# A four-layer megakernel on one core: the last batch's experts and second layer in two halves of 256 queries, gather units of eight heads, and a new written-out order

## The chip, the cores and the metric

The program runs on one core of one Trainium2 chip. The metric is the time of one execution on the device in microseconds (us). Before the change the median of three runs is 822.5 us (820.88 to 830.18). TensorE is called PE, VectorE DVE, ScalarE ACT, GpSimd POOL and SyncE SP.

## The reference, cut to what matters

x has 4 batches of 512 queries and 128 features. Four residual steps follow each other: a cross attention, a mixture of experts, a second attention that gathers a few positions, and one selected linear layer.

```python
x = x + tanh(g_xattn[0]) * L0_xattn(layernorm(x), ctx_1024, mask, ...)   # 16 heads of 8, 154 keys
x = x + tanh(g_ffn[0])   * L0_ffn(layernorm(x), ...)                     # router, 8 experts + 1 shared, hidden 512
x = x + tanh(g_xattn[1]) * L1_xattn(ctx_1024, ctx_1024, layernorm(x), ...)
x = x + tanh(g_ffn[1])   * L1_ffn(layernorm(x), ...)                     # one of 8 matrices

# L0_ffn: every expert is computed for every query and weighted
out = silu(xf @ Ws1 + bs1) @ Ws2 + bs2
for e in range(8):
    h = silu(xf @ We1[e] + be1[e]) @ We2[e] + be2[e]
    out = out + sum(tg * (ti == e), axis=-1)[:, None] * h

# L1_xattn: each query and head has 5 taps; each reads K and V at two neighbouring rows
loc_x = mod(ref + off + loc, sign_lens);  ix = ...;  i0 = floor(ix);  i1 = i0 + 1
sk = 0.5 * (w0 * gather(Kh, i0) + w1 * gather(Kh, i1))
sv = 0.5 * (w0 * gather(Vh, i0) + w1 * gather(Vh, i1))
attn = softmax(sum(Qh * sk) / sqrt(8), over the 5 taps);  ctx = sum(attn * sv)
```

## The kernel before, in words

All work is cut into pieces. Each piece has a name of the form KIND.batch.numbers, and the string `ORDER` (L57) lists all of them once, in one order. Every engine's program walks the same list and emits its own part of each piece, so the order of instructions on each engine is written by hand in that string, and semaphores alone couple the engines. A batch is 512 queries, that is 4 tiles of 128.

- **A0 to A5** are the first attention. A0a normalizes, A0b makes queries and sends them through a scratch tensor, A1.b.t finds the maxima of tile t (PE L822 and L825, DVE L1241), A2 sends them out and back by DMA, A3.b.f.u computes scores and exponentials, A4a/A4b turn the context, A5a/A5b project and add it.
- **F0a, F0b, F0c, F0g, F0h, F0d, F0e** are norm, transposes and router of the experts. F1.b.e.c is chunk c of expert e: the up product into one of two UP banks (three f16 matmuls of 512 columns, L914), silu on ACT (L662), and a quarter of the down product of expert e-1 (L751) into one of two DOWN banks. With chunk 0 of expert e DVE weighs expert e-2 into acc (L1069, L1071). F2 adds acc to x (L1328).
- **G0a to G0e** prepare the second attention: norm, transposes, the query products (L719 to L727), the tap positions on DVE (L1334 to L1362), their transposes (G0d), and their way through `scratch_positions` (SP L473) into the one-hot source buffers (SP L389, L401). **G1.b.u** is a gather unit: DVE compares positions with row numbers (L1055, and for each fifth unit L1053), PE multiplies the one-hot matrix with the table of keys and values (32 matmuls of 32 columns in L950, 8 of 128 in L955), ACT copies the values (L689), DVE multiplies the keys with the query (L1375), and after five units reduces (L1380). A unit covers 4 heads, 1 tap and 4 tiles, so a batch has 20 units. RING has two banks, and the one-hot buffer four slots: SP loads unit u+3 when PE has finished unit u-1.
- **G2a, G2b, G2c** are softmax over the taps and the weighted sum, all at once for batches 0 to 2, and for batch 3 in four quads of four heads (L1388 to L1417). **G3a to G3d** are output projection, norm and last layer of batches 0 to 2, **Z0 to Z3** the same for batch 3, in two halves of two tiles. **T**, **W** and **S** prepare tables and weights.

The transposes and small products share one bank, MISC: each use waits until the one before it has been read. The norm waits for a reciprocal root on POOL (L516). Batch 3 has buffers of its own within QAf, so that its G0 can overlap with batch 2. The order of the end of batch 3 before is:

```python
F1.3.9.0-3 F2.3 G1.2.15-16 G0a.3 G1.2.17 G0b.3 G1.2.18 G0c.3 G1.2.19 G2a.2.0 G2b.2.0 G0d.3 G2c.2.0-3 G0e.3
G1.3.0-3 G3a.2 G1.3.4 G2a.3.0 G3b.2 G1.3.5 G2b.3.0 G1.3.6 G2c.3.0 G1.3.7 G3c.2 G1.3.8-9 ... G2c.3.3 Z0.0-1
```

## Time and profile before

| | us |
|---|---|
| median of 3 runs | 822.5 |
| the three runs | 820.88, 822.5, 830.18 |
| span of the profiled execution, first to last instruction | 827.5 |
| PE busy | 594.3 |
| DVE busy | 488.1 |
| ACT busy | 244.6 |
| POOL busy | 42.7 |

The profiled execution has no second clock beside its span: the span is 5 us above the median of the runs and inside their range, so sums below are made in the span, and the difference that they give is put onto the median. In a timeline row stand start, duration, engine, line, operation, tiles and shapes, and in brackets the idle time of the engine ahead of it with what ended it. Rows of several instructions (x4) give the stretch they fill together.

### The profile page before, as it was taken

Reading aid. Unit: us, or ns where it says so; the run is one execution under the profiler, and the core shown is the slowest. Engines: PE = TensorE matmul, PEld = TensorE weight load, DVE = VectorE, ACT = ScalarE, POOL = GpSimd, SP = SyncE. Lnnn points to the kernel's source line nnn. Section 1 sums busy time; section 2 is a strip of 40 time slices with the busy share of each in tenths; the row PEclk is TensorE's granted clock in tenths of the full one; section 3 lists DMA queues with packets and bytes.
Section 4 is the critical chain, followed back from the end, with each engine's and each line's share of the span. In section 5 each row is a group of like instructions: output and inputs, shape, how many; then the busy total and the mean of one; then the engine's idle time right before and its main releaser. Section 6 shows DMA issues by size and latency. Waiting matters only on the chain.

```text
span 827.5 us, 14660 instructions
## 1 busy us (share of the span) xinstructions
PE 594.3 (72%) x6038; PEld 419.1 (51%) x6038; DVE 488.1 (59%) x1173; ACT 244.6 (30%) x421; POOL 42.7 (5%) x52
## 2 busy tenths in 40 slices
PE   2265766979997799677677697988769997406553
PEld 1133222744575588643355486853438887405542
DVE  5757445471146626689256455787355565688775
ACT  0010442305554233105343232315245332201110
POOL 1700000000002000000002000000000000000000
PEclk9967795999999899799888798999979999757655
DMA  3591000400000467600000669300003693058430
GB/s 92 131 248 31 20 2 0 69 1 13 1 1 1 73 190 243 211 1 6 15 7 3 136 208 263 108 6 1 13 0 94 193 248 115 1 159 251 114 135 13
DMA packets 40233, 70.71 MB, mean 85 GB/s; under 512 B 9739, under 2 KB 26492, under 8 KB 39964
## 3 DMA queue, kind: packets, MB, share of 16 engines
q1 hardware_dynamic: 30676, 63.64, 27.8%
q10 hardware_dynamic: 9492, 6.14, 2.6%
q8 instruction: 48, 0.79, 0.4%
q14 instruction: 17, 0.14, 0.1%
HBM read 65.82 MB, written 3.95 MB: 84 GB/s over the span
## 4 chain that ended last, share of the span: by engine, by line
PE 49%; DVE 27%; DMA 9%; issue 6%; ACT 5%; SPq 2%; POOL 1%; POOLq 0%; DVEq 0%; ACTq 0%
PE DOWN L751 12%; PE UP L914 9%; PE RING L950 5%; PE RING L955 3%; DMA OHA<-scratch_positions 3%; DVE nmax L1241 3%; PE MISC L716 2%; PE MISC L725 2%; DVE xn L1026 2%; PE RING L822 2%; DVE OHA L1055 2%; DVE dots L1380 1%; DVE GV L1442 1%; DMA OHA<-scratch_q_parts 1%; PE SUM L738 1%
## 5 line engine op out<-in xcount | busy, mean ns | idle before, releaser
L751 PEld LDWEIGHTS DOWN<-W,hT 128*128 128x128 f32 x1152 | 153.7, 196 | 22.0 <-issue 2.9
L751 PE MATMUL DOWN<-W,hT 128*128 128x128 f32 x1152 | 154.3, 279 | 0.2 <-ACT hT L662 0.2
L662 ACT ACTIVATE hT<-UP,b 128x512 f32<-128x512 f32 x144 | 98.5, 688 | 157.0 <-PE UP L914 156.5
L914 PE MATMUL UP<-xnTf,W 128*128 128x512 f16 x432 | 124.7, 404 | 5.0 <-ACT hT L662 4.6
L950 PE MATMUL RING<-TAB,OHA 128*128 128x32 f16 x2560 | 78.5, 180 | 55.7 <-DVE OHA L1055 34.6
L950 PEld LDWEIGHTS RING<-TAB,OHA 128*128 128x128 f16 x2560 | 74.3, 98 | 63.3 <-DVE OHA L1055 40.8
L689 ACT ACTIVATE GV<-RING 128x256 f32<-128x256 f32 x80 | 30.9, 386 | 150.5 <-PE RING L955 150.5
L1071 DVE SCALAR_TENSOR_TENSOR acc<-DOWN,W,acc 128x128 f32<-128x128 f32 x128 | 36.0, 344 | 59.9 <-PE DOWN L751 53.2
L1055 DVE TENSOR_SCALAR OHA<-OHA,cst 128x2048 f16<-128x2048 bf16 x80 | 59.5, 748 | 13.3 <-DMA OHA<-scratch_positions 12.7
L1241 DVE TENSOR_REDUCE nmax<-RING 128x3 f32<-128x462 f32 (+1 forms) x96 | 53.8, 585 | 15.2 <-PE RING L825 11.2
L914 PEld LDWEIGHTS UP<-xnTf,W 128*128 128x128 f16 x432 | 42.5, 103 | 37.1 <-issue 9.8
L955 PE MATMUL RING<-TAB,OHA 128*128 128x128 f16 x640 | 57.8, 244 | 0.0
L1375 DVE TENSOR_TENSOR prod<-RING,Qx 128x256 f32<-128x256 f32 x60 | 25.4, 423 | 54.0 <-ACT GV L689 53.7
L516 POOL TENSOR_TENSOR rstd<-ve,mhalf 128x4 f32<-128x4 f32 x15 | 15.1, 1009 | 714.3 <-DVE ve L1023 714.3
L955 PEld LDWEIGHTS RING<-TAB,OHA 128*128 128x128 f16 x640 | 43.6, 109 | 0.0
L627 ACT ACTIVATE PT<-RING 128x512 f32<-128x512 f32 x54 | 30.9, 601 | 32.4 <-PE SUM L738 15.6
L716 PE MATMUL MISC<-cst,xn 128*128 128x128 f32 x60 | 12.7, 350 | 36.5 <-DVE xn L1026 36.5
L822 PE MATMUL RING<-mb,identb 128*128 128x462 bf16 (+1 forms) x72 | 27.2, 377 | 14.6 <-DVE nmax L1241 12.2
L1026 DVE TENSOR_SCALAR xn<-X,mv,rstd 128x128 f32<-128x128 f32 x60 | 23.0, 559 | 17.0 <-POOL rstd L516 17.0
L847 PE MATMUL RING<-mbM,identb 128*128 128x512 bf16 x48 | 19.9, 415 | 13.8 <-DMA QAf<-scratch_max_parts 7.9
L716 PEld LDWEIGHTS MISC<-cst,xn 128*128 128x128 f32 x60 | 8.7, 176 | 40.4 <-DVE xn L1026 28.0
L1269 DVE RECIPROCAL rden<-MISC 128x16 f32<-128x16 f32 x16 | 4.1, 258 | 40.9 <-PE MISC L864 40.9
(321 smaller groups left out, 801.1 us busy)
## 6 DMA issues: line engine op xcount, KB each, us to landing
OHA<-scratch_positions SPq DMA_DIRECT2D x80, 512.0 KB, 5.6
OHA<-scratch_tail_positions SPq DMA_DIRECT2D x48, 160.0 KB, 4.8
OHA<-scratch_positions SPq DMA_DIRECT2D x16, 160.0 KB, 3.9
hT<-in_w ACTq DMA_DIRECT2D x3, 768.0 KB, 6.6
W<-in_w ACTq DMA_DIRECT2D x3, 768.0 KB
scratch_q_parts<-qs SPq DMA_DIRECT2D x4, 384.0 KB, 2.5
QAf<-scratch_q_parts SPq DMA_DIRECT2D x3, 384.0 KB
X<-in_x ACTq DMA_DIRECT2D x4, 256.0 KB, 4.8
```

Source lines behind the costliest of these rows:

```text
L627: act.activation(PTs[i % PS], RING[:, i % 2, :], ACT.Exp).then_inc(p_ready, 1)
L662: act.activation(hT[:, i % HS, :], UP[:, i % 2, :], ACT.Silu, bias=b1[:, e, c:c + 1], scale=1.0 / W1SCALE).then_inc(h_ready, 1)
L716: last = pe.transpose(MISC[0:width, t * 128:(t + 1) * 128], src[:, t, :], ident)
L751: last = pe.matmul(DOWN[:, n % 2, t * 128:(t + 1) * 128], hT[:, (k + c) % HS, t * 128:(t + 1) * 128], W2[:, e, c, :], start=(c == 0), stop ...
L822: pe.matmul(o, identb[:], mb[:, t, :].unsqueeze(1).broadcast_to((128, n, S2)), start=True, stop=False)
L914: last = pe.matmul(UP[:, i % 2, :], W1[:, pw, e, c * 128:(c + 1) * 128], xnTf[:, b % 2, px], start=(n == 0), stop=(n == 2))
L950: pe.matmul(o[:, t, j, :], OHM[:, i % RINGS, j, t * 128:(t + 1) * 128], TAB[:, b, 0, part, quad * NQ + j, :], start=((j, t, part) == (0, 0 ...
L955: last = pe.matmul(o[:, t], OHR[:, (b * NQ + quad) % 2, n, t * 128:(t + 1) * 128], TAB[:, b, 1, part, quad * NQ:(quad + 1) * NQ, :], start ...
L1026: last = dve.tensor_scalar(xn[:, t, :], X[:, b, t, :], mv[:, t, 0:1], rstd[:, t:t + 1], ALU.subtract, ALU.mult)
L1055: dve.tensor_scalar(OHM[:, i % RINGS], JBM[:, i % RINGS], cst[:, C_K0:C_K0 + 1], None, ALU.is_equal).then_inc(oh_ready, 1)
L1071: last = dve.scalar_tensor_tensor(out=acc[:, t, :], in0=o, scalar=W9[:, b % 2, t, e:e + 1], in1=acc[:, t, :], op0=ALU.mult, op1=ALU.add)
L1241: dve.tensor_reduce(nmax[:, h:h + n, t], RING[:, i % 2, 0:n * S2].rearrange("p (h k) -> p h k", h=n), AX.X, ALU.max, negate=True).then_inc ...
```

## The change

The items of the work from F0 on are no longer the four batches but five: batches 0, 1 and 2 whole, and batch 3 as item 3 (tiles 0 and 1) and item 4 (tiles 2 and 3). An item of two tiles has expert pieces of 256 columns, and its down products stand in every second chunk only. Its gather units take 8 heads of one tap over 2 tiles, so each of the two items has 10 units, in two groups of five, with as many matmuls and elements in a unit as before. A load of a unit is 8 rows of 512 bytes for each partition where it was 4 rows that lie together, and the loads of a group's tail rows are 8 DMAs of 80 KB where they were 4 of 160 KB. Z is now item 4 alone, one tile in each half, and item 3 goes through G3. Three semaphores become several (`k0_out`, `kparts_in[b]`, `qa_in[b]`), with the same waits. The whole of `ORDER` is new.

```diff
+ITEMS = ((0, 0, 4), (1, 0, 4), (2, 0, 4), (3, 0, 2), (3, 2, 2))
 ORDER = """
-    K.0 A0a.0 A0b.0 P.0 K.1 V.0 A1.0.0-1 T.0.0 T.3.0 A1.0.2 T.1.0 T.0.1 A1.0.3 T.3.1 S.0 A2.0 T.1.1 S.1-2
+    K.0 A0a.0 A0b.0 P.0 K.1 V.0 A1.0.0-3 T.0.0 T.3.0 T.1.0 T.0.1 T.3.1 S.0 A2.0 T.1.1 T.2.0 S.1-2 A3.0.0.0-4
...
+    G1.2.17 F0b.4 G1.2.18 F1.4.0.0 F0c.4 G0a.3 F0g.4 G1.2.19 G0b.3 F1.4.0.1-2 G0c.3 F1.4.0.3 F1.4.1.0-3 F0h.4
...
+            def of_item(i):
+
+                b, t0, nt = ITEMS[i]
+                return b, slice(t0, t0 + nt), nt, nt * 128, slice(t0 * 128, (t0 + nt) * 128), NQ * NT // nt
...
+                row = u % NK * H + u // NK * hu
+                sp.dma_start(unit_view(JBM, n), dj[b, row:row + hu, cols].partition_broadcast(128)
+                             ).then_inc(jb_in[n % RINGS], 16)
...
+                for j in range(hu):
+                    sp.dma_start(tail_view(JBR, k)[32 * (j % 4):32 * (j % 4) + 32, j // 4],
+                                 rows[hu * g + j, :, cols].partition_broadcast(32)).then_inc(jbr_in[k % 2], 16)
...
-                            last = pe.matmul(UP[:, i % 2, :], W1[:, pw, e, c * 128:(c + 1) * 128],
-                                             xnTf[:, b % 2, px], start=(n == 0), stop=(n == 2))
+                            last = pe.matmul(UP[:, i % 2, 0:wide], W1[:, pw, e, c * 128:(c + 1) * 128],
+                                             xnTf[:, b % 2, px, 0:wide], start=(n == 0), stop=(n == 2))
...
-                    if e >= 1:
-                        down(b, e - 1, c)
+                    if e >= 1 and c * nt % NC == 0:
+                        down(b, e - 1, c * nt // NC)
...
-                    for j in range(NQ):
-                        for t in range(NT):
+                    for j in range(hu):
+                        for t in range(nt):
```

First place, PE near the start: the end of the maxima of batch 0 (RING) and the tables of batches 0 and 3 (MISC). Before:

```order
25 L822 MATMUL RING<-mb0,identb 128x308
26 L825 MATMUL RING<-KA0,QAf 128x154 x2
27 L822 MATMUL RING<-mb0,identb 128x308
28 L825 MATMUL RING<-KA0,QAf 128x154 x2
29 L791 MATMUL MISC<-bparts,pickT 128x256
30 L792 MATMUL MISC<-acc,GV 128x256
```

After:

```order
49 L888 MATMUL RING<-mb0,identb 128x308
50 L891 MATMUL RING<-KA0,QAf 128x154 x2
51 L888 MATMUL RING<-mb0,identb 128x308
52 L891 MATMUL RING<-KA0,QAf 128x154 x2
53 L857 MATMUL MISC<-bparts,pickT 128x256
54 L858 MATMUL MISC<-acc,GV 128x256
```

The tables, which wait for a load, stood after the maxima of the second tile (rows 5 to 28); now the maxima of all four tiles (rows 5 to 52) come first.

Second place, DVE where the last experts end: acc is weighed for the last time, x gets it, and the norm for the gather begins. Before:

```order
L1071 SCALAR_TENSOR_TENSOR acc<-DOWN,W,acc 128x128 x8
L1328 SCALAR_TENSOR_TENSOR X<-acc,tg,X 128x512
L1055 TENSOR_SCALAR OHA<-OHA,cst 128x2048
L1375 TENSOR_TENSOR prod<-RING,Qx 128x256
L1055 TENSOR_SCALAR OHA<-OHA,cst 128x2048
L1375 TENSOR_TENSOR prod<-RING,Qx 128x256
L1018 BN_STATS st<-X 128x6 x4
L1021 BN_AGGR mv<-st 128x2 x4
L1023 TENSOR_SCALAR ve<-mv 128x4
L1026 TENSOR_SCALAR xn<-X,mv,rstd 128x128 x4
L1055 TENSOR_SCALAR OHA<-OHA,cst 128x2048
```

After, for item 4:

```order
L1143 SCALAR_TENSOR_TENSOR acc<-DOWN,W,acc 128x128 x2
L1410 SCALAR_TENSOR_TENSOR X<-acc,tg,X 128x256
L1091 BN_STATS st<-X 128x6 x2
L1094 BN_AGGR mv<-st 128x2 x2
L1096 TENSOR_SCALAR ve<-mv 128x2
L1099 TENSOR_SCALAR xn<-X,mv,rstd 128x128 x2
L1417 TENSOR_TENSOR QAf<-MISC,cst 128x160
L1422 TENSOR_TENSOR QAf<-QAf,cst 128x160
```

Gather units of batch 2 stood between the steps of batch 3's preparation; between those of item 4's preparation nothing stands.

Third place, PE, the preparation of the last gather. Before, for batch 3, from the transposes of the norm to the offsets:

```order
L716 MATMUL MISC<-cst,xn 128x128 x4
L950 MATMUL RING<-TAB,OHA 128x32 x32
L955 MATMUL RING<-TAB,OHA 128x128 x8
L722 MATMUL MISC<-bparts,pick 128x512
L725 MATMUL MISC<-WqT,QAf 128x128 x4
L927 MATMUL MISC<-QAf,WqT 128x512
L950 MATMUL RING<-TAB,OHA 128x32 x32
L955 MATMUL RING<-TAB,OHA 128x128 x8
L722 MATMUL MISC<-bparts,pick 128x320
L725 MATMUL MISC<-WoffT,QAf 128x80 x4
L950 MATMUL RING<-TAB,OHA 128x32 x32
```

After, from the output projection of item 3 to the first unit of item 4:

```order
L791 MATMUL MISC<-WoT,QAf 128x128 x2
L817 MATMUL DOWN<-W,hT 128x128 x4
L782 MATMUL MISC<-cst,xn 128x128 x4
L788 MATMUL MISC<-bparts,pick 128x256
L791 MATMUL MISC<-WqT,QAf 128x128 x2
L995 MATMUL MISC<-QAf,WqT 128x256
L788 MATMUL MISC<-bparts,pick 128x160
L791 MATMUL MISC<-WoffT,QAf 128x80 x2
L782 MATMUL MISC<-cst,QAf 80x128 x2
L788 MATMUL MISC<-bparts,pick 128x512
L791 MATMUL MISC<-Wsel,QpT 128x128 x4
L1021 MATMUL RING<-TAB,OHA 128x32 x32
```

The gather units between the steps are gone. Now the ten units of item 3 lie ahead of this stretch, among the last expert pieces.

## Rows read from the trace of the kernel before

**Rows 1.** The page, busy time of an engine

```profile
PE 594.3 (72%) x6038; PEld 419.1 (51%) x6038; DVE 488.1 (59%) x1173; ACT 244.6 (30%) x421; POOL 42.7 (5%) x52
```

**Rows 2.** Stretches: length, busy us of PE, PEld, DVE, ACT, POOL, clock, DMA, GB/s

```profile
475.00:600.00 125.00, 105.96 (x1325) 76.44 (x1323) 76.98 (x149) 40.38 (x73) 1.01 (x1) 0.97 0.34 102
610.00:647.00 37.00, 34.47 (x227) 25.96 (x226) 19.63 (x69) 21.31 (x33) 1.01 (x1) 0.96 0.28 83
647.00:697.00 50.00, 48.71 (x847) 43.72 (x846) 28.41 (x58) 16.98 (x32) 0.00 (x0) 1.00 0.67 197
697.00:743.00 46.00, 11.95 (x197) 10.06 (x195) 35.21 (x62) 6.66 (x14) 1.01 (x1) 0.66 0.27 76
743.00:808.00 65.00, 37.86 (x826) 34.28 (x826) 48.85 (x100) 9.72 (x25) 1.01 (x1) 0.63 0.55 165
```

**Rows 3.** Timeline, PE, up products of two neighbouring expert pieces

```profile
642.56 0.81 PE L914 MATMUL UP<-xnTf,W 128*128 128x512 f16 x3
...
644.10 0.81 PE L914 MATMUL UP<-xnTf,W 128*128 128x512 f16 x3
```

**Rows 4.** Timeline, waits ahead of the last batch: PE, PE, PE and DVE

```profile
52.72 0.40 PE L791 MATMUL MISC<-bparts,pickT 96*128 96x256 bf16 x1 [3.91 <-DMA acc<-in_wvT]
...
168.66 0.37 PE L822 MATMUL RING<-OHA,identb 128*128 128x462 bf16 x1 [2.73 <-DMA OHA<-scratch_q_parts]
...
465.36 1.08 PE L716 MATMUL MISC<-cst,pos 128*80 128x128 f32 x4 [6.76 <-DVE pos L1357]
...
588.97 0.75 DVE L1035 SCALAR_TENSOR_TENSOR X<-MISC,tg,X 128x512 f32<-128x512 f32 x1 [3.00 <-PE MISC L725]
```

**Rows 5.** Groups by line and shape: busy us, mean ns

```profile
L1055 DVE TENSOR_SCALAR OHA<-OHA,cst 128x2048 f16<-128x2048 bf16 x80 | 59.5, 748 | 13.3 <-DMA OHA<-scratch_positions 12.7
...
L662 ACT ACT_TABLE_LOAD x8 | 10.3, 1283 | 0.1
```

**Rows 6.** Timeline, ACT, a table load and what follows

```profile
610.50 1.28 ACT L662 ACT_TABLE_LOAD   x1
611.79 1.37 ACT L662 ACTIVATE hT<-UP,b 128x512 f32<-128x512 f32 x2
```

**Rows 7.** Timeline, DVE, from the softmax of batch 2 to the last reduction

```profile
723.80 0.83 DVE L1423 TENSOR_TENSOR dots<-dots,wts 128x640 f32<-128x640 f32 x1
...
741.33 0.88 DVE L1053 TENSOR_SCALAR OHA<-OHA,cst 128x2560 f16<-128x2560 bf16 x1
...
745.43 0.43 DVE L1375 TENSOR_TENSOR prod<-RING,QAf 128x256 f32<-128x256 f32 x1 [1.89 <-ACT GV L689]
...
806.75 1.49 DVE L1380 TENSOR_REDUCE dots<-prod 128x160 f32<-128x1280 f32 x1
```

**Rows 8.** Timeline, preparation of batch 3 (G0b to G0e): PE, DVE, SP

```profile
707.59 0.63 PE L722 MATMUL MISC<-bparts,pick 96*128 96x512 bf16 x1
...
710.72 1.12 PE L927 MATMUL MISC<-QAf,WqT 128*128 128x512 f32 x2 [1.36 <-ACT QAf L668]
...
714.65 0.49 DVE L1339 TENSOR_TENSOR QAf<-QAf,cst 128x320 f32<-128x320 f32 x1
...
720.30 0.48 DVE L1357 TENSOR_SCALAR QAf<-QAf 128x320 f32<-128x320 f32 x1
...
727.74 0.32 SPq L473 DMA_DIRECT2D scratch_positions<-jT  x1
...
729.40 1.77 SPq L401 DMA_DIRECT2D OHA<-scratch_positions  x4
```

**Rows 9.** Timeline, a norm of two tiles in the last step

```profile
817.69 0.49 DVE L1478 BATCH_NORM_STATS2 st<-X 128x6 f32<-128x128 f32 x2
...
819.97 0.60 DVE L1487 TENSOR_SCALAR xn<-X,mv,rstd 128x128 f32<-128x128 f32 x2
```

**Rows 10.** DMA issues: KB each, median us to landing

```profile
OHA<-scratch_positions SPq DMA_DIRECT2D x80, 512.0 KB, 5.6
...
GV<-in_w SPq DMA_DIRECT2D x1, 512.0 KB, 7.6
```

More of the change, by code:

```diff
@@ L224, in build, with groups @@
-        wtss = [wts[:]] * (B - 1) + [own[3].rearrange("p (n w) -> p n w", w=2)]
+        def of_item(i):
+            b, t0, nt = ITEMS[i]
+            return b, slice(t0, t0 + nt), nt, nt * 128, slice(t0 * 128, (t0 + nt) * 128), NQ * NT // nt
+        def groups(i):
+            return H // of_item(i)[5]
+        lone = [i for i in range(NI) if ITEMS[i][0] == SPLIT]
+        QpTs, Qxs, Qcs, poss, wtss, GVs, dotss, sms = ([] for _ in range(8))
+        GVf = GV[:].rearrange("p n t c -> p (n t c)")
@@ L314, in build @@
         qa_clear = sem("qa_clear")
-        qa_in = sem("qa_in")
+        qa_in = [sem(f"qa_in_{b}") for b in range(B)]
         sa_ready = sem("sa_ready")
@@ L677, in _ @@
                     act.wait_ge(misc_ready, m + 1)
-                    act.activation(jT[:], MISC[0:HN, :], ACT.Identity).then_inc(jT_ready, 1)
+                    act.activation(jTs[b], MISC[0:HN, 0:of_item(b)[3]], ACT.Identity).then_inc(jT_ready, 1)
                     act.wait_ge(jT_ready, b + 1)
@@ L877, in _ @@
                     pe.wait_ge(xn_ready, norm_at["F0a", b] + 1)
-                    transposes(m, xn)
+                    transposes(m, xn, of_item(b)[2])
                 elif kind == "F0b":
+                    wide = of_item(b)[3]
                     take_misc(m)
-                    pe.matmul(MISC[0:32, :], Wr1[:], xnT[:], start=True, stop=True).then_inc(misc_ready, 1)
+                    pe.matmul(MISC[0:32, 0:wide], Wr1[:], xnT[:, 0:wide], start=True, stop=True).then_inc(misc_ready, 1)
                 elif kind == "F0c":
                     take_misc(m)
-                    for t in range(NT):
+                    for t in range(of_item(b)[2]):
                         last = pe.matmul(MISC[:, t * 8:(t + 1) * 8], r1[:, t * 128:(t + 1) * 128], Wr2[:],
@@ L1065, in weigh @@
                     dve.wait_ge(down_free, n)
-                for t in range(NT):
+                for t in range(of_item(b)[2]):
                     o = DOWN[:, n % 2, t * 128:(t + 1) * 128]
@@ L1212, in _ @@
                             dve.wait_ge(ld_x, 16 * (B - 1))
-                    norm(b, (kind, b))
+                    nb, tiles, nt = (b, slice(0, NT), NT) if kind == "A0a" else of_item(b)[0:3]
+                    norm(nb, tiles.start, nt, (kind, b))
                 elif kind == "A0b":
```

522 lines of the change are left out of this document (290 added, 232 removed).

## The prediction

> **What bounds the kernel now.** I read the page's busy times first, then stretches of the span, and then the timeline where the stretches show idle time. No engine is full over the whole span: PE is busy for 72% of it, DVE for 59% [rows 1]. The reader should see in the stretches that the bound changes. From 475 to 600 us PE is busy for 85% and DVE for 62%. From 610 to 647, the first half of batch 3's experts, PE is at 93%; from 647 to 697, experts mixed with gather units of batch 2, at 97% beside a DVE at 57%. From 697 to 743 the experts are used up: PE is at 26%, and DVE at 77% works alone on the last products, the preparation of batch 3 and the softmax of batch 2. From 743 to 808, the gather of batch 3, PE is at 58% and DVE at 75% [rows 2]. So the last 130 us are a chain in which DVE and the round trip of a gather unit (one-hot on DVE, matmuls, copy on ACT, product on DVE) set the pace, and PE has 61 us of idle time in 697 to 808 (111 less 11.95 and 37.86) that no expert is there to fill. The change holds back half of batch 3's experts to lie beside DVE's work there, and pays with a second preparation.
>
> A full expert piece comes every 1.54 us (644.10 less 642.56) [rows 3]; one of 256 columns I put at half, 0.77.
>
> **The change part by part.** I cut the kernel at five instructions that both versions have, and estimate each stretch. The terms are rounded to 1 us.
>
> (1) Start to the first up product of batch 3 (609.7 us before). The work is the same and its order is new. What can go are waits. The tables after the second tile's maxima wait 3.91 for a load; now 24 groups of maxima, which need nothing of it, stand ahead, so I take 3.9. The first maxima of batch 1 wait 2.73 for a load that now has more expert pieces ahead of it: 2.7. The transposes of the positions wait 6.76 for DVE's 14 steps, in batch 1 and its like in batch 0 and 2; more expert pieces stand there, and I take half of one wait in each of two batches, 6. The addition at 588.97 waits 3.00 for a product whose bank MISC is also used by the second layer of batch 1; that step (G3d) moves behind the last context piece, and I take 3.0 and 1 for its own product, in batches 2 and 3: 8 [rows 4]. Together 20.6. Against them stand four of the eight more table loads that the new list gives ACT, as silu and exp alternate more often, of 1.28 each [rows 5], half of them with PE waiting: 2.6. Sum −18. The ends: all four kinds of waits are replaced by the next late thing and only the two loads and one addition are won, less all table loads (−8); or both of every kind are won fully (−27). I take the middle, as most of these waits are of PE in stretches where it is the bound.
>
> (2) First up product of batch 3 to the first unit of batch 2: 609.7 to 647.2, 37.5. PE is at 93%, with 20 full pieces (30.8). Now there are 24 or 25 half pieces (19) and the same preparation of batch 2, whose chain on DVE, MISC and the positions' way through DRAM I put at 34, as PE no longer hides in front of it. −4 (−7 to 0).
>
> (3) First unit of batch 2 to its last reduction: 647.2 to 723.8, 76.6. Before, PE had 20 pieces (28) and 20 units at 1.57 (31). Now 15 half pieces (10) and 17 units (27) stand ahead of the end, 37 us of PE, which I put at 41, as PE was at 97% only where it had more than DVE. Then come three units, the norms for the experts of item 4 and the gather of item 3 and the router's steps on DVE: 16.6. Together 57.6, −19 (−24 to −12).
>
> (4) To the first product of item 3's gather: 723.80 to 745.43, 21.6 before [rows 7]. DVE alone sets this: the softmax and weighted sum of batch 2, 17.5 (723.80 to 741.33), and the restart of the units, 4.1 (741.33 to 745.43). Added are the positions of item 3 (5.2), the router's last step (0.6) and the weighing of six or seven half experts (3.8 at 0.57 each); the experts themselves, 33 half pieces or 25 us, lie beside it on PE. +10 (+7 to +14).
>
> (5) To the end: 745.43 to 827.5, 82.1. Twenty units with their softmax quads stay, with the same number of elements. Added:
> - The preparation of item 4 for its gather, with nothing beside it. A two-tile norm 2.9 [rows 9], transposes 0.9; the queries with their copies 3.3 (for four tiles they stood from 707.59 to 711.84, a unit's matmuls among them); the offsets 1.0 and 14 steps on DVE 4.2 (four tiles: 6.1, from 714.65 to 720.78); transposes and copy 0.9; the write to DRAM 2.0 (727.74 to 729.40, and its issue); eight tail loads at 0.44, 3.5 (four took 1.77) [rows 8]; the landing of the last, 4.5, between the shortest seen and the unit's median of 5.6 [rows 10]; the restart, 4.1, less one round of 2.1 that the break spares (61.3 from first product to last reduction less the quads of softmax gives 2.1 for a unit) [rows 7]. Sum 25.2.
> - Output projection, norm and their copies for item 3, ahead of it: 2.9, 0.5 and 2.9, 6.3.
> - The weighing of the last half experts and F2: 2.7.
> - The last step has one tile in each half where it had two: −3.
> Sum +31 (+24 to +40).
>
> −18 −4 −19 +10 +31 = 0. The span stays at 827.5, and the median at 822.5; I say 822.
>
> How much rests on cover: the preparation of item 4 costs its full 25 because the list puts nothing beside it. PE falls idle in it, and the granted clock, 0.63 to 0.66 on average where PE was at 26% and 58% and 1.00 where it was at 97% [rows 2], will be low when the units start again. Queued behind the wait for item 4's positions are, on SP, the store of item 2, and all loads of units; nobody else waits for that store.
>
> The table loads as a rule: a load took 1.28 us, and the next activation starts 0.01 us behind it (610.50 and 1.28, then 611.79) [rows 6], so that the eight more that the list of the change has (27 where there were 19, all functions together) are 10.3 us of ACT. In the Trainium skill, ScalarE: Activation LUTs, What ACT_TABLE_LOAD costs, a switch of tables costs a drain of about the same size besides the load; by that, as an estimate, the eight would be 21 us. By the row ACT, at 30% busy, hides most of either.
>
> **The rivals.**
>
> *Faster: the stretches with experts beside DVE's work fill both engines.* Take (1) at −25, and (3) and (4) as one: their work on PE is 37 + 5 + 25 = 67 us and on DVE about 75 (28.4 and 35.2 from 647 to 743, and 12 for what is added). Where both had work, their shares summed to 154 to 156% (97 and 57; and 147 from 475 to 600) [rows 2]; (67 + 75)/1.56 = 91, or 89 as put above, so nothing is added here; but if DVE reaches 90% it is 83, −6. With −7 in (1) and 3 of the weighing hidden, the sum is −16: 806. For it: DVE's idle time in 743 to 808 is all due to round trips, which experts in between would fill. Against it: in 475 to 600, with experts at hand, the sum was no better than 147.
>
> *Slower: the loads of the units become the bound.* A unit's load has the same 512 KB, but in pieces of 512 bytes where a partition's rows lay together in 4 KB, eight times as many. With the long pieces the DMA share was 0.55 at 165 GB/s and 0.67 at 197 [rows 2]. The nearest row of short pieces, a load of 512 KB of weights, landed in 7.6 where a unit's median is 5.6 [rows 10]. If the rate is held at the 197 GB/s seen, a unit with its share of tails (640 KB) takes 3.3 us, which is more than the 2.1 of a round; over the 14 of 20 units whose loads aren't ahead, that is 1.2 each, +17: 839. It decides from a landing of over 6.3 us (three rounds, as three loads are ahead). For it: the rows of 7.6 and the shares. Against it: the weights' load shared its time with other loads, and the 20 units' bytes (13.1 MB) over the 65 us of the gather need 200 GB/s, which was had at a share of 0.67.
>
> In the Trainium skill, DMA: Bandwidth & Descriptors, Specifications, the line rate asks for pieces of at least 512 bytes; by this rule the halves cost nothing, and the rival would be void.
>
> *Slower too: the new order wins nothing early.* If (1) is 0, because each wait that goes is followed by the next one of its size, the sum is +18: 840. For it: PE is at 85% there, so most of the span is its work. Against: the four waits are named, and two are loads with free work at hand.
>
> **How the numbers follow.** Forecast, within 1% of the median (what a measurement of this kernel can tell from no change): 0.37. Faster by over 1%, by the first rival or by (5) at its low end: 0.35. Slower by over 1%: 0.28, of which the loads 0.16 and the early order 0.12. The ends of the sum are wide apart, since each of five terms carries 5 us or more; in quadrature (9, 3, 6, 4, 8) they give 14. The likeliest case has 814 to 831 for itself; the range for 8 in 10 is 802 to 842.
>
> **What would show it.** In the changed kernel's profile: (1) the first up product with 256 columns of batch 3 starts near 592; if at 601 or later, the early waits were replaced. (2) and (3): first unit of batch 2 near 625, its last reduction near 683. (4): the first product of item 3 near 714. (5): between the last addition of the experts into x and the first matmul of item 4's gather lie some 23 us with PE nearly idle; if under 18, the chain was priced too high. The loads of 8 x 512 bytes land in under 6.3 us, or one-hot steps on DVE wait for DMA and the slower rival holds. ACT has 27 table loads, with little waiting for it. The sum of PE's and DVE's shares from 625 to 745 above 165% would show the faster rival. The forecast is wrong as a whole if the time leaves 814 to 831, and by its reasons if two terms miss by more than their ends and cancel.

## The result: slower, 841.8 us beside 825.2

The changed kernel took 841.82 us (median of 4 runs, 836.01 to 849.12) beside 825.2 for the kernel before (4 runs, 820.88 to 830.18: the three named above and one of 827.91). The ratio is 1.0165, with a 95% interval of 1.0091 to 1.0239: slower, by 0.9 to 2.4%. A few executions come out slower at a lower granted clock whatever the kernel (here the one of 849.12; later one of 956.12 in down_odd8 and one of 859.47 in inter_odd8), and the ratios, though not the medians, leave such ones out. The forecast was 822 and no change; the time is inside the range (802 to 842) at its very end. The profiled execution of the changed kernel was the slowest of its four, so I read a second one of the same program, after_rep below (839.72, span 837.9), wherever lengths are compared.

In the changed kernel L982, L817, L728, L755, L1127, L1460 and L1465 are what L914, L751, L662, L689, L1055, L1375 and L1380 were. The page of its first profile:

```profile
PE 619.7 (73%) x6146; PEld 438.1 (52%) x6154; DVE 496.2 (59%) x1223; ACT 261.6 (31%) x475; POOL 45.5 (5%) x55
...
L1127 DVE TENSOR_SCALAR OHA<-OHA,cst 128x2048 f16<-128x2048 bf16 x80 | 59.7, 747 | 21.1 <-DMA OHA<-scratch_positions 20.6
```

DVE's and ACT's busy times rose by 8.1 and 17.0 us, PE's by 25.4 (20.7 in after_rep) [rows 1]; DVE's wait for positions rose from 12.7 to 20.6 us (18.4 in after_rep) [rows 5]. The stretches say where the time is lost. Columns as in [rows 2]; kernel after_rep, cut at the marks explained below:

```profile
592.40:631.00 38.60, 31.87 (x233) 26.90 (x234) 17.31 (x57) 16.95 (x36) 0.90 (x1) 0.81 0.33 90
631.00:688.70 57.70, 43.03 (x870) 38.66 (x868) 37.56 (x87) 16.20 (x40) 2.02 (x2) 0.82 0.57 173
688.70:722.70 34.00, 30.49 (x266) 25.70 (x265) 28.34 (x56) 19.29 (x39) 0.00 (x0) 0.95 0.41 100
722.70:750.60 27.90, 18.87 (x408) 17.40 (x406) 22.87 (x53) 7.71 (x17) 1.01 (x1) 0.93 0.42 119
750.60:793.00 42.40, 13.43 (x98) 9.94 (x99) 18.26 (x53) 3.32 (x9) 2.02 (x2) 0.54 0.20 55
793.00:822.50 29.50, 14.86 (x356) 13.50 (x351) 18.52 (x35) 3.62 (x10) 0.00 (x0) 0.73 0.67 158
645.00:665.00 20.00, 14.71 (x347) 13.33 (x345) 11.91 (x23) 3.55 (x9) 0.00 (x0) 0.83 0.95 276
```

The reader should see three things. From 688.7 to 722.7, where the held-back experts lie beside the softmax of batch 2, PE is busy for 90% and DVE for 83%: this part of the change works as meant. From 750.6 to 793.0, the preparation of item 4, PE is at 32% and DVE at 43% for 42 us. And from 645 to 665, in the middle of batch 2's units, the DMA engines are at 95%.

To compare all kernels I use marks that every trace has: the first silu of batch 3, ACT's copy of batch 2's first unit, the end of batch 2's last reduction, the first product of batch 3 (or item 3), the end of the last reduction of item 3, the first product of item 4, the last reduction. Stretch (1) to (5) are those of the prediction, but that its first two cuts, a product and a unit's start on PE (609.7 and 647.2), lie 2.1 and 1.5 us ahead of the first two marks here (611.8 and 648.7). Each length is the difference of two starts or ends in the timeline of its own profile:

| kernel | (1) | (2) | (3) | (4) | (5) | of (5): item 3, to item 4, item 4, end | span |
|---|---|---|---|---|---|---|---|
| before | 611.8 | 36.9 | 75.1 | 21.7 | 82.1 | | 827.5 |
| predicted | -18 | -4 | -19 | +10 | +31 | | 827.5 |
| after_rep | 592.4 | 38.7 | 57.6 | 34.0 | 115.2 | 27.9, 42.5, 29.4, 15.5 | 837.9 |
| difference | -19.4 | +1.8 | -17.5 | +12.3 | +33.1 | | +10.4 |
| changed, first profile | 600.2 | 37.6 | 59.8 | 34.0 | 115.7 | 27.5, 43.0, 29.6, 15.5 | 847.3 |
| late_new | 607.1 | 37.2 | 59.4 | 34.0 | 115.5 | 27.6, 43.3, 29.0, 15.5 | 853.2 |
| early_new | 603.3 | 38.0 | 76.0 | 21.7 | 80.9 | | 819.8 |
| early_new2 | 600.3 | 37.0 | 75.2 | 21.7 | 80.7 | | 814.8 |
| start_new | 606.3 | 37.2 | 75.3 | 21.7 | 82.2 | | 822.6 |
| maxima_first | 609.5 | 36.9 | 75.1 | 21.7 | 81.8 | | 824.9 |
| long_rows | 592.9 | 37.5 | 59.1 | 32.6 | 114.5 | 27.9, 42.9, 28.2, 15.5 | 836.5 |
| sp_clear | 592.8 | 36.8 | 59.8 | 34.0 | 114.9 | 27.8, 43.3, 28.4, 15.5 | 838.4 |
| tails_later | 592.9 | 38.7 | 57.8 | 34.0 | 115.7 | 27.7, 43.1, 29.3, 15.5 | 839.0 |
| early_loads | 592.7 | 37.6 | 60.5 | 34.0 | 105.9 | 27.8, 34.1, 28.5, 15.5 | 830.7 |
| down_odd | 596.1 | 34.3 | 58.0 | 34.6 | 118.2 | 28.2, 45.7, 28.8, 15.5 | 841.2 |
| down_odd8 | 591.7 | 35.0 | 61.1 | 34.6 | 116.4 | 28.9, 43.1, 28.8, 15.5 | 838.8 |
| interleave | 590.5 | 38.7 | 59.9 | 32.7 | 108.8 | 42.8, 22.3, 28.2, 15.5 | 830.6 |
| inter_odd8 | 593.5 | 34.3 | 58.7 | 34.6 | 108.8 | 43.3, 22.3, 27.8, 15.5 | 830.0 |
| three | 601.9 | 35.2 | 62.1 | 34.6 | 101.7 | 43.2, 19.9, 23.2, 15.5 | 835.6 |
| half_after | 599.4 | 37.5 | 56.1 | 34.0 | 114.8 | 27.5, 42.8, 28.9, 15.5 | 841.8 |
| half_odd8 | 588.8 | 34.2 | 55.7 | 36.2 | 116.3 | 29.0, 42.9, 28.8, 15.5 | 831.1 |
| half_before | 608.5 | 36.7 | 75.0 | 21.7 | 81.9 | | 823.8 |

Stretch (1) varies by 11 us between kernels that are the same up to there (588.8 to 600.2, and 601.9 in three, whose profiled run was the slowest of ten). The others repeat within about 2 us, (3) within 3. So an edit is judged by its stretch, and the time of the whole by its ratio to the kernel before, which ran beside each group of runs on the same chip; the groups ran on five chips, so medians of different groups compare less well.

### The profile page after: what moved, and what is told of

Same layout as the page of the kernel before. It is cut to its first block, busy times and chain, and to the rows that moved or that the text cites. A ratio compares the mean times of both kernels' runs of the same rounds, so it can differ in the third digit from the quotient of the medians.

```text
span 847.3 us, 15087 instructions
## 1 busy us (share of the span) xinstructions
PE 619.7 (73%) x6146; PEld 438.1 (52%) x6154; DVE 496.2 (59%) x1223; ACT 261.6 (31%) x475; POOL 45.5 (5%) x55
## 4 chain that ended last, share of the span: by engine, by line
PE 47%; DVE 23%; ACT 6%; DMA 6%; issue 4%; SPq 3%; POOL 2%; POOLq 0%; ACTq 0%; DVEq 0%
PE DOWN L817 12%; PE UP L982 9%; DMA OHA<-scratch_positions 5%; PE RING L1021 4%; DVE nmax L1315 3%; PE RING L1028 3%; PE MISC L791 2%; PE MISC L782 2%; DVE xn L1099 2%; POOL rstd L576 2%; DVE OHA L1127 2%; SPq L459 2%; PE SUM L804 2%; PE SUM L803 1%; DVE dots L1465 1%
## 5 line engine op out<-in xcount | busy, mean ns | idle before, releaser
L817 PEld LDWEIGHTS DOWN<-W,hT 128*128 128x128 f32 x1152 | 156.5, 202 | 28.6 <-ACT hT L728 11.6
L817 PE MATMUL DOWN<-W,hT 128*128 128x128 f32 x1152 | 162.7, 288 | 5.8 <-ACT hT L728 4.8
L728 ACT ACTIVATE hT<-UP,b 128x512 f32<-128x512 f32 (+1 forms) x180 | 105.1, 601 | 158.4 <-PE UP L982 158.1
L982 PE MATMUL UP<-xnTf,W 128*128 128x512 f16 (+1 forms) x540 | 131.9, 369 | 3.2 <-ACT hT L728 2.9
L1021 PEld LDWEIGHTS RING<-TAB,OHA 128*128 128x128 f16 x2560 | 73.6, 98 | 52.3 <-DVE OHA L1127 39.5
L755 ACT ACTIVATE GV<-RING 128x256 f32<-128x256 f32 x80 | 30.7, 384 | 142.7 <-PE RING L1028 142.7
L982 PEld LDWEIGHTS UP<-xnTf,W 128*128 128x128 f16 x540 | 54.6, 106 | 37.0 <-issue 11.8
L1127 DVE TENSOR_SCALAR OHA<-OHA,cst 128x2048 f16<-128x2048 bf16 x80 | 59.7, 747 | 21.1 <-DMA OHA<-scratch_positions 20.6
L576 POOL TENSOR_TENSOR rstd<-ve,mhalf 128x4 f32<-128x4 f32 x18 | 18.2, 1009 | 718.8 <-DVE ve L1096 718.8
L1028 PE MATMUL RING<-TAB,OHA 128*128 128x128 f16 x640 | 55.3, 237 | 0.0
L1460 DVE TENSOR_TENSOR prod<-RING,Qx 128x256 f32<-128x256 f32 x60 | 25.3, 422 | 46.2 <-ACT GV L755 45.8
L782 PE MATMUL MISC<-cst,xn 128*128 128x128 f32 x62 | 14.1, 360 | 42.5 <-DVE xn L1099 42.5
L1028 PEld LDWEIGHTS RING<-TAB,OHA 128*128 128x128 f16 x640 | 41.8, 106 | 0.0
L687 ACT ACTIVATE PT<-RING 128x512 f32<-128x512 f32 x54 | 30.6, 598 | 20.1 <-PE SUM L804 11.2
L888 PE MATMUL RING<-mb,identb 128*128 128x462 bf16 (+1 forms) x72 | 26.2, 365 | 10.1 <-DVE nmax L1315 8.2
L891 PE MATMUL RING<-KA,QAf 128*128 128x154 bf16 x192 | 26.0, 239 | 0.0
```

The costliest lines, as they stand in the source:

```text
L576: pool.tensor_tensor(rstd[:], ve[:], mhalf[:], ALU.pow).then_inc(rstd_ready, 1)
L728: act.activation(hT[:, i % HS, 0:wide], UP[:, i % 2, 0:wide], ACT.Silu, bias=b1[:, e, c:c + 1], scale=1.0 / W1SCALE).then_inc(h_ready, 1)
L755: act.activation(of_group(GVs[b][:, n], g, 16 * of_item(b)[5]).rearrange("p t (m d) -> p t m d", d=DK), gathered(i, 1), ACT.Identity).then ...
L782: last = pe.transpose(MISC[0:width, t * 128:(t + 1) * 128], src[:, t, :], ident)
L817: last = pe.matmul(DOWN[:, n % 2, t * 128:(t + 1) * 128], hT[:, (k + c) % HS, t * 128:(t + 1) * 128], W2[:, e, c, :], start=(c == 0), stop ...
L982: last = pe.matmul(UP[:, i % 2, 0:wide], W1[:, pw, e, c * 128:(c + 1) * 128], xnTf[:, b % 2, px, 0:wide], start=(n == 0), stop=(n == 2))
```

## The experiments

**The changed kernel again (after_rep).** No edit.

> The changed kernel once more, for a second profile and an interval. If the loss of 13 to 20 us is its own, it comes out at 836 to 843 us beside 821 to 828 for the kernel before, and the five stretches keep their lengths to within 2 us each; if the profiled execution was merely a disturbed one with a low clock, the stretches that were longer than predicted (first part 598 us, second 37.5) come out 5 us shorter each.

839.63 us (839.14 to 840.08), ratio 1.0154 (1.0117 to 1.0191). The loss is the change's own. The first stretch was 7.8 us shorter than in the first profile, the second 1.1 longer: of the two lengths that looked too long by the prediction, the first was that execution's, the second wasn't.

**Early order alone (early_new), late part alone (late_new).** Whole batches with the new order up to `F0c.3`; halves with the old order up to there.

```diff
-ITEMS = ((0, 0, 4), (1, 0, 4), (2, 0, 4), (3, 0, 2), (3, 2, 2))
+ITEMS = ((0, 0, 4), (1, 0, 4), (2, 0, 4), (3, 0, 4))
```

> New order up to the first expert piece of batch 3, and from there the whole batch 3 in the old order and the old units of 4 heads. Theory A (the early order gains what the profile shows, 12 us, and the end loses): 811 us, 12 below before. Rival B (the early gain is bought with a lower clock or given back where the old end begins): within 3 us of before, 820 to 826.

> Old order up to the first expert piece of batch 3, and from there the halves in the new order. Theory A (the parts add up): 12 us above the changed kernel, 852 us or so, 28 above before. Rival B (early order and end aren't independent): the changed kernel's own 841 us or less.

early_new took 817.24 us beside 826.69, ratio 0.9883 (0.9828 to 0.9938); late_new 855.7, ratio 1.0351 (1.0316 to 1.0385). So the written-out order wins 9.5 us, between the two expectations, and the halves lose 29 under the old beginning, as expected of parts that add up. They don't quite add up (19.5, measured 13), and why stays open: the difference lies mostly in stretch (1), which varies by more than that. The split has a share in stretch (1) too, since in the halves the norm, transposes and router in front of the first expert are of two tiles. From the start of that norm to the first silu it is 10.7 us in after_rep (581.72 to 592.38) and 15.5 in early_new2, with the same order (584.85 to 600.30); under the old order it is 8.4 in late_new (598.70 to 607.12) and 12.2 before (599.55 to 611.79). So 4 to 5 us of stretch (1)'s 19.4 are the split's, not the order's.

**The early order once more (early_new2).**

> The same kernel as early_new (whole batches, new order up to the first experts of batch 3), for a tighter interval. Theory: 9 us below before, ratio 0.989; in its first part (to the first silu of batch 3) 603 us, where the changed kernel has 592 to 593, as its norm, router and transposes there are of four tiles. Rival (the 0.988 was chance): ratio 0.995 or more, as start_new's 0.993 would allow.

815.55 us (6 runs, 812.74 to 822.79) beside 828.37, ratio 0.9859 (0.9815 to 0.9902). This is faster than the kernel before, by 1.0 to 1.9%, and than the changed one.

**Where the early gain is made (start_new, maxima_first).** Whole batches; the new order only up to `F0c.0`, and the old order with one move:

```diff
-    K.0 A0a.0 A0b.0 P.0 K.1 V.0 A1.0.0-1 T.0.0 T.3.0 A1.0.2 T.1.0 T.0.1 A1.0.3 T.3.1
...
+    K.0 A0a.0 A0b.0 P.0 K.1 V.0 A1.0.0-3 T.0.0 T.3.0 T.1.0 T.0.1 T.3.1
...
```

> Whole batches; the new order only up to the first experts of batch 0 (some 130 us), then the old order. In the traces so far the first silu of batch 0 ends at 131 to 132 in every kernel with the new order and at 140.6 with the old one, and what lies behind adds only 0 to 10 us. Theory A (the early gain is made there): 9 us below before, 818, as early_new. Rival B (the later moves, G3d behind the last context piece, make it): within 3 us of before.

> Whole batches and the old order with one move: the maxima of all four tiles of batch 0 ahead of the tables. My prediction's price for it: 3.9 us, the wait for the load (823). Rival (the tables then lie beside DVE's and ACT's work of the attention, and the whole 9 us come from this move): 818.

start_new 822.2 beside 827.98, ratio 0.9927 (0.9899 to 0.9954); maxima_first 826.62, ratio 0.9974 (0.9951 to 0.9996). The one move is worth 2 us, the first 130 us together 6, and what lies behind them in early_new another 4 to 6 by the ratios. Neither pure theory held: the gain is spread. The predicted 3.9 for the move was too much, since the tables' own waits for DVE go on behind it.

What start_new has beyond maxima_first shows in the PE row that starts the scores of batch 0, the first that reads the maxima back from DRAM. The kernel before, maxima_first, start_new:

```profile
88.16 0.61 PE L847 MATMUL RING<-mbM,identb 128*128 128x512 bf16 x1 [5.10 <-DMA QAf<-scratch_max_parts]
```

```profile
85.70 0.61 PE L911 MATMUL RING<-mbM,identb 128*128 128x512 bf16 x1 [4.55 <-DMA QAf<-scratch_max_parts]
```

```profile
82.88 0.61 PE L911 MATMUL RING<-mbM,identb 128*128 128x512 bf16 x1 [0.16 <-DMA QAf<-scratch_max_parts]
```

The new order has the table T.2.0 in this wait; my prediction didn't name it. Of the waits that it named, in after_rep the one of 2.73 is gone, and the transposes of the positions of batches 0 and 1 wait 4.14 and 3.78 us where it was 2.15 and 6.76: 1.0 won, not 6. The same wait for the maxima fell in batch 2 from 2.78 to 0.55.

**Pieces of 4 KB for the units of the halves (long_rows).** Each half's positions lie together in DRAM.

```diff
-                sp.dma_start(unit_view(JBM, n), dj[b, row:row + hu, cols].partition_broadcast(128)
+                sp.dma_start(unit_view(JBM, n), rows_of(i)[row:row + hu].partition_broadcast(128)
...
+                at = b * HN * S + cols.start * HN
+                return dj.rearrange("b n s -> (b n s)")[at:at + HN * wide].rearrange("(n s) -> n s", s=wide)
```

> The changed kernel with the positions of each half in a stretch of their own in DRAM, so that the 8 rows of a unit's load lie together (4 KB) and only the rows of a first group's tails stay short. Rival slower-by-loads: units of items 3 and 4 no longer wait for their loads (8 us of idle time in item 4 go, and some of the issue times of 2.9 us), 8 to 12 us faster than the changed kernel, 830 us. Theory queue (the waits come from what stands ahead on SP, not from the short pieces): less than 3 us faster.

842.74 us (838.29 to 845.15), 3 above the changed kernel: the length of the pieces costs nothing that shows. DVE still waits for the loads in item 4, 5.02 us ahead of one unit, where after_rep waits 3.61 and 4.06 ahead of two. First long_rows, then after_rep, timeline of DVE:

```profile
802.68 0.75 DVE L1139 TENSOR_SCALAR OHA<-OHA,cst 128x2048 f16<-128x2048 bf16 x1 [5.02 <-DMA OHA<-scratch_positions]
```

```profile
798.93 0.76 DVE L1127 TENSOR_SCALAR OHA<-OHA,cst 128x2048 f16<-128x2048 bf16 x1 [3.61 <-DMA OHA<-scratch_positions]
...
804.08 0.75 DVE L1127 TENSOR_SCALAR OHA<-OHA,cst 128x2048 f16<-128x2048 bf16 x1 [4.06 <-DMA OHA<-scratch_positions]
```

**Clearing SP's queue (sp_clear), moving the tail loads (tails_later).**

```diff
-                if g:
+                if g and i != NI - 1:
                     sp.wait_ge(jt_out, 16 * NK * (i + 1))
...
-                    for n in range(NK):
+                    for n in range(NK if b != NI - 1 else 0):
...
-    G3d.2 G1.4.0-5
+    G1.4.0-5 G3d.2
```

```diff
-                    if n % NK == 0 and n // NK + 1 < groups(b):
+                    at = 2 if b == NI - 1 else 0
+                    if n % NK == at and n // NK + 1 < groups(b):
```

> The changed kernel without the five tail writes of item 4 (its second group's tails are read from the first scratch tensor, same bytes, same piece size) and with item 2's last layer and store behind unit 5 of item 4. Theory queue (units 3 and 4 of item 4 wait 3.6 and 4.1 us because SP issues their loads behind five writes, the wait for them and the store): 7 us faster than the changed kernel, 832 to 833. Rival loads (the 512-byte pieces are slow by themselves, or the second layer's product just moves into the units): within 3 us.

> The changed kernel with the eight tail loads of item 4's second group behind unit 2 in place of unit 0. Theory queue (unit 4's load stands behind 3.8 us of eight issues): its wait of 4.1 us goes, 3 to 4 us faster, 836. Rival rate (11 loads put 2.2 MB on the DMA engines at 260 GB/s, and unit 4 is late by that): within 1.5 us.

840.14 us and 841.91, ratios 1.0118 and 1.0159 (after_rep 1.0154): neither is clearly faster. In sp_clear unit 3 waits 0.9 us instead of 3.6 but unit 4 5.1 instead of 4.1, and the first ones wait more; in tails_later the wait moves on to the second group's tails, 5.4:

```profile
806.87 0.89 DVE L1126 TENSOR_SCALAR OHA<-OHA,cst 128x2560 f16<-128x2560 bf16 x1 [5.38 <-DMA OHA<-scratch_tail_positions]
```

Added up over item 4, DVE waits for loads for 18.9 us in after_rep, 18.1 in long_rows, 18.7 in sp_clear and 20.1 in tails_later: the edits move the wait and don't shorten it. All loads must be issued and moved from an empty pipe. The SP rows of after_rep:

```profile
780.28 3.67 SPq L459 DMA_DIRECT2D OHA<-scratch_positions  x8
784.00 3.78 SPq L445 DMA_DIRECT2D OHA<-scratch_positions  x3
787.82 4.07 SPq L541 DMA_DIRECT2D scratch_tail_positions<-jT  x5
```

Eight issues take 3.67 us, about 0.46 each. But three loads take 3.78 to issue, of which the third alone takes 2.67, and the first write behind them 2.21: SP is held there, with up to 2.2 MB under way. That the rate of the loads is what item 4 runs into is argued from this, not shown by a run.

**Item 4's loads ahead of its preparation (early_loads).** Its units read item 3's positions; item 4's own are computed and not used.

```diff
+                if i == NI - 1:
+                    cols = of_item(i - 1)[4]
...
-    G2a.3.1 G2b.3.1 F1.4.9.1 ... F2.4 G0a.4 G0b.4 G0c.4 G0d.4 G0e.4
+    G0e.4 G2a.3.1 G2b.3.1 F1.4.9.1 ... F2.4 G0a.4 G0b.4 G0c.4 G0d.4
```

> The changed kernel, but item 4's units read item 3's positions (so item 4's own positions are worked out and not used), their loads and one-hots stand behind item 3's last unit, and no tail rows are written for item 4. What is left of item 4's preparation is its computation on PE, ACT, DVE. In the changed kernel 14.4 us lie between the end of the offsets' steps and the first product, 9.6 of them DVE's wait for the loads, and units 3 and 4 wait 7.7 more. Theory (the way through DRAM and the empty load pipe cost as much as the computation): 17 us faster, 823. Rival (the loads are limited by rate wherever they stand): 8 us or less.

831.89 us (830.34 to 834.2), 7.7 below after_rep; by the ratios to the kernel before, 1.0029 and 1.0154, it is 10. That is nearer to the rival than to the theory. The way to item 4 is 8.4 us shorter (34.1 instead of 42.5), but item 4's units are not faster (28.5 and 29.4); one waits 4.65 for its load even so. Of the 24 us from item 4's norm to its first one-hot in after_rep (763.71 to 787.81), the computation takes 14.6 (to 778.27), and the positions' way through DRAM 9.5.

**Units beside item 4's preparation (interleave).**

```diff
-    G1.3.0 G3b.2 G1.3.1-3 F1.4.7.3 F1.4.8.0-3 G3c.2 G1.3.4-6 G2a.3.0 G1.3.7 F1.4.9.0 G2b.3.0 G1.3.8 G2c.3.0 G1.3.9
-    G2a.3.1 G2b.3.1 F1.4.9.1 G2c.3.1 G3a.3 G3b.3 F1.4.9.2 G3c.3 F1.4.9.3 F2.4 G0a.4 G0b.4 G0c.4 G0d.4 G0e.4 G3d.2
+    G1.3.0 G3b.2 G1.3.1 F1.4.7.3 F1.4.8.0-3 G3c.2 F1.4.9.0-3 F2.4 G1.3.2 G0a.4 G1.3.3 G0b.4 G1.3.4-5 G0c.4 G1.3.6
+    G2a.3.0 G1.3.7 G2b.3.0 G0d.4 G1.3.8 G2c.3.0 G1.3.9 G0e.4 G2a.3.1 G2b.3.1 G2c.3.1 G3a.3 G3b.3 G3c.3 G3d.2
```

> The changed kernel with units 2 to 9 of item 3 placed between the steps of item 4's preparation and the last expert pieces ahead of them. Theory cover (from the last reduction of item 3 to the first product of item 4 42 us pass with DVE busy for 18 of them, since nothing lies beside that chain): 12 us faster than the changed kernel, 828. Rival (the chain's steps each wait behind a unit on DVE and MISC, as in batch 3 before, and win back little): under 4 us.

834.77 us (10 runs, 832.36 to 842.44), ratio 1.0094 (1.006 to 1.0128): 5 faster than the changed kernel, between the two expectations. The way to item 4 fell by 20.2 us to 22.3, and item 3's units took 14.9 more. In (5) DVE's waits for loads are 10.1 us, where they are 19.1 in after_rep.

**Down products of a half in the odd chunks (down_odd, down_odd8).** In after_rep's second stretch the eight down products that stand behind every second half piece start 1.65 and 1.94 us apart, and each half expert's first down product waits for ACT. Timeline of PE, after_rep (the last row is cut off by the end of the window):

```profile
621.35 1.16 PE L817 MATMUL DOWN<-W,hT 128*128 128x128 f32 x8 [0.24 <-ACT hT L728]
...
623.00 1.06 PE L817 MATMUL DOWN<-W,hT 128*128 128x128 f32 x8
...
624.94 0.71 PE L817 MATMUL DOWN<-W,hT 128*128 128x128 f32 x4 [0.24 <-ACT hT L728]
```

From 621.35 to 624.94 is one half expert: 3.59 us for four pieces, 0.90 each where I had taken 0.77. The edit is this one, and down_odd8 has the same but that the last expert's down products stay in the even chunks:

```diff
-                    if e >= 1 and c * nt % NC == 0:
-                        down(b, e - 1, c * nt // NC)
+                    if e >= 1 and (c + 1) * nt % NC == 0:
+                        down(b, e - 1, (c + 1) * nt // NC - 1)
```

> The changed kernel with the down products of a half item in the odd chunks (1 and 3) in place of the even ones, so that another piece lies between the last silu of an expert and the down product that reads it. Theory A (four half pieces take 3.59 us where two whole ones take 3.08, because each expert waits 0.5 us for its silu; 20 half experts, of which some 14 lie where PE is the bound): 7 us faster than the changed kernel, 832 to 833, and a half expert comes every 3.1 us. Rival B (these waits lie beside waits of other engines): within 2 us of it.

> The changed kernel with the down products of a half item in the odd chunks for experts 1 to 7 and the last one (piece group 9) where it was. With all in the odd chunks the stretch to the first unit of batch 2 fell from 38.6 to 34.3 us, but the last down product (1.9 us at the low clock) came to lie ahead of F2 of item 4, where DVE waited 2.5 for it, and the time was no shorter. Theory: now 4 us faster than the changed kernel, 835 to 836, with 34.3 us in the stretch and 42.4 from item 3's last reduction to item 4's first product. Rival (what PE wins ahead of batch 2's units is taken back where the units wait for DVE and loads): within 1.5 us of the changed kernel.

Timeline of PE, down_odd8:

```profile
617.74 1.06 PE L817 MATMUL DOWN<-W,hT 128*128 128x128 f32 x8
...
619.29 1.06 PE L817 MATMUL DOWN<-W,hT 128*128 128x128 f32 x8
...
620.84 1.06 PE L817 MATMUL DOWN<-W,hT 128*128 128x128 f32 x8
```

Now 3.10 us for a half expert (617.74 to 620.84), and stretch (2) is 4.4 and 3.7 us shorter. The times are not: 844.08 (842.98 to 848.25) and 842.0 (4 runs, ratio 1.0142, 1.0077 to 1.0208). Both missed the gain expected of them, 7 and 4 us. In down_odd the last down product came to lie ahead of F2 of item 4, where DVE waits 2.49 for it, and the way to item 4 is 3.2 longer; down_odd8 mends that (43.1), and its stretch (3) is 3.5 longer instead. That asked for the next three runs.

**Half of batch 2's loads left out (half_after, half_odd8, half_before).** For batch 2 alone a unit loads two of its four rows, so the values gathered there are not the reference's.

```diff
+                view = unit_view(JBM, n)
+                if i == 2:
+                    hu = hu // 2
+                    view = view[:, 0:hu]
```

> The changed kernel with half of each unit's load left out for batch 2 alone (two of four rows; the other half of the slot keeps old positions, so the values gathered there are not the reference's). From 645 to 665 us the changed kernel's DMA engines are busy for 95% at 269 to 283 GB/s, and DVE waits for them. Theory loads (batch 2's units without experts between them run at the rate of their loads, 640 KB in 2.4 us): the stretch from its first unit to its last reduction falls from 57.7 by 3 to 5 us, and the time by 3 to 5. Rival (the round trip PE, ACT, DVE sets their pace): under 1 us.

> The same on the kernel with the down products in the odd chunks, whose stretch was 61.1 us where the changed kernel has 57.7. Theory loads: this stretch falls by 6 to 8 us, since the 3.6 us won ahead of it were taken back by the loads, and the time is 832 or less, below half_after by 3. Rival: as half_after, no difference between the two.

> The same on whole batches in the old order (the kernel before in the changed kernel's form). There experts lie between batch 2's units, PE is busy for 97% from 647 to 697 us and the DMA engines for 67%. Theory loads: no change, ratio 0.998 to 1.002 to the kernel before. If it is 3 us or more faster, the loads cost there too and the difference is not the experts'.

Stretch (3) of down_odd8 fell from 61.1 to 55.7, of the changed kernel from 57.6 (59.8 in its first profile) to 56.1, and of the kernel before not at all (75.1, 75.0; ratio 0.9996, 0.9966 to 1.0027). The whole times show no gain that can be told from none: 837.72 and 838.25, ratios 1.0140 and 1.0126 where the kernels with all loads have 1.0154 and 1.0142, and the expected 3 us between the two are not there. What DVE waits for in stretch (3) says how much the loads are. First down_odd8, then half_odd8 (waits of DVE: us in total, times, longest):

```profile
DVE OHA L1128 <- DMA OHA<-scratch_positions: 7.1, 4, 3.1
```

```profile
DVE OHA L1132 <- DMA OHA<-scratch_positions: 2.4, 2, 2.2
```

| kernel | (3) | DVE's waits for loads in it | the rest |
|---|---|---|---|
| after_rep | 57.6 | 3.7 | 53.9 |
| changed, first profile | 59.8 | 5.6 | 54.2 |
| down_odd | 58.0 | 4.5 | 53.5 |
| down_odd8 | 61.1 | 7.1 | 54.0 |
| inter_odd8 | 58.7 | 5.2 | 53.5 |
| three | 62.1 | 8.9 | 53.2 |
| half_after | 56.1 | 1.3 | 54.8 |
| half_odd8 | 55.7 | 2.4 | 53.3 |

The rest hardly moves, so what differs in (3) from one split kernel to the next is the wait for loads; the kernel before has none there. In after_rep a longer wait, 14.9 us, is for ACT's copies of the gathered values, that is for the round trip of a unit. From 645 to 665 us, first half_odd8, then down_odd8, then the kernel before:

```profile
645.00:665.00 20.00, 11.13 (x290) 10.08 (x291) 15.18 (x30) 2.91 (x8) 1.01 (x1) 0.90 0.55 137
```

```profile
645.00:665.00 20.00, 12.14 (x308) 10.85 (x306) 11.78 (x19) 3.07 (x8) 0.00 (x0) 0.83 0.91 274
```

```profile
645.00:665.00 20.00, 19.06 (x355) 17.04 (x354) 10.27 (x22) 7.08 (x13) 0.00 (x0) 1.00 0.62 189
```

In the kernel before experts fill PE between the units, and the loads have time at a share of 0.62. In the halves too few pieces are left in batch 2's units to fill PE, and for a part of the stretch they run into the rate of their loads: 274 GB/s at a share of 0.91, with PE at 61%. In down_odd8 the 3.7 us won ahead of them come back as 3.4 more of waiting for loads; in down_odd and inter_odd8 only 0.8 and 1.5 do.

**Edits together (three, inter_odd8).** three is interleave, down_odd and sp_clear; inter_odd8 is interleave and down_odd8.

> The three edits together on the changed kernel. If they add up: 26 us faster than the changed kernel, 813, and 1% under the kernel before. If the gap that the units fill was the place where the loads and the half experts waited too, 8 us less than that: 821.

> The units of item 3 between the steps of item 4's preparation, with the down products as in the run beside this. If both gains are of their own: 5 and 4 us under the changed kernel, 830 to 831. If the best of the split kernel stays above the kernel before (826 to 828), the split with its second preparation costs more than any cover here gives back.

three took 829.45 us (10 runs, 822.07 to 837.44), ratio 1.0009 (0.9975 to 1.0043), where 813 or 821 was expected; inter_odd8 833.09 (10 runs), ratio 1.0068 (1.0034 to 1.0102), where 830 to 831 was. The cover brings the split back to the kernel before, not under it. inter_odd8 is interleave within 2 us, so the down products' place gives nothing that the times can tell; its profile has (2) to (5) 3.5 us shorter than interleave's (236.6 and 240.1). In three item 4's units take 23.2 us where every other kernel has 27.8 to 29.6: sp_clear, worth nothing alone, seems to be worth some 5 once item 3's units cover the start of the loads: DVE's waits for loads in (5) are 4.4 us in three, 9.6 in inter_odd8 and 10.1 in interleave. That wasn't tried apart from down_odd.

## Why the prediction was wrong

The sum was to be 0 and is +10.4 in the profile of after_rep, +13 between the medians. The signs of four terms and the main mechanism hold, the held-back experts beside DVE's work and a second preparation with nothing beside it; the term of stretch (2) had even its sign wrong, and is over half of the miss.

- **(1), -18, measured -19.4.** The size is right by luck, for the reasons are half wrong. Order alone gives -8.5 to -11.5 (early_new, early_new2), of which my named waits are a part: the tables' 3.9 gave 2, the positions' 6 gave 1.0. Two waits for the maxima that I hadn't named, 5.10 and 2.78, fell to nothing and 0.55. And I had put the split's effect on this stretch at nothing, where item 3's norm and router, of two tiles, gave 4 to 5. The rival "the new order wins nothing early" is refuted.
- **(2), -4, measured +1.8. This is the step that failed most**, and it failed where I "put at half, 0.77" a piece of 256 columns. It is 0.90: the down products stand in the even chunks, one up product behind the last silu they read, and each half expert loses 0.5 us (3.59 against 3.10). down_odd8 gives 35.0, so this is 3.7 of the 5.8 missed. The rest wasn't tried. A part of it is likely PE's clock, which I had expected to be low in (5) alone: its granted clock in (2) is 0.81 in after_rep and 0.98 before. Behind idle times of 2.59 and 1.10 us, the first of them for batch 2's positions, where the kernel before waits for nothing, it is 0.50, that is 1.2 GHz, from 614 to 620, and eight down products take 1.92 us (618.39) where they take 1.06 at 623.00. And the runs show more: with the down products moved, the kernel isn't shorter, so the 0.90 alone doesn't account for the loss.
- **(3), -19, measured -17.5.** Right in size. I had PE as its bound ("37 us of PE, which I put at 41"), but PE is at 75% in it. Of its 57.6 us DVE waits 14.9 for ACT's copies, the round trip, and 3.7 for loads, and the half loads take most of the latter away. The rival of the loads named this resource, but for the wrong reason: the waits are in the units of batch 2 too, whose pieces are as long as before. Pieces of 512 bytes cost nothing that long_rows could show. In the Trainium skill, DMA: Bandwidth & Descriptors, Specifications, the line rate needs transfers of at least 512 bytes; the trace agrees.
- **(4), +10, measured +12.3.** DVE waits 2.47 for the offsets' product of item 3 and 0.99 for the exponentials; I had DVE working without a gap.
- **(5), +31, measured +33.1.** The chain from the norm of item 4 (763.71) to its first one-hot (787.81) took 24.1 us where my steps give 23.2, and PE idled in it for 16.8 of them, at a granted clock of 0.50. Missed is that the units behind it start on an empty load pipe and wait 3.61 and 4.06 more; the last step gave back a little more than counted, 15.5 from the last reduction to the end where it was 19.2, -3.7 for my -3.
- **The table loads** were as read: L728 has 12 where L662 had 8, of 1283 ns each. In after_rep the silu starts at 592.38, 0.01 behind a load at 591.09 of 1.28, and the exponential ahead of that load ends at 591.06. The drain that the Trainium skill adds to the load (ScalarE: Activation LUTs, What ACT_TABLE_LOAD costs) isn't to be seen in these rows, and they decide here.
- **The first rival (faster)** had its mechanism and not its size: in (4) PE's and DVE's shares sum to 173%, over the 156 that I took as the most (the rows that I named give 154), but (4) is only 34 us, and the shares in (3) are 75% and 65%. Over the 625 to 745 of my sign they sum to 152%, under the 165 that would have shown it.

The chance of 0.28 for slower was too low: each of the five terms was priced at what its named work costs, and four of the five came out above that, by 1.5 to 5.8 us. In at least three of them, (2), (4) and (5), waits show that I had not counted. The sum of such terms should have leaned upward.
